# Layer 0 of a two-layer graph network: exponentials copied next to the messages, two products of 256 and 265 columns per tile in place of 512 and 9

## The chip, the cores and the metric

The kernel runs on one core of one Trainium2 chip. The metric is the device time of one execution in microseconds (us). Two executions are compared by their medians; a lower time is better.

## The reference, cut to what matters

There are 6250 nodes with 512 features, and 100000 edges sorted by their target node. Targets are drawn as 6250·u², so low node numbers have many edges and high ones few. Both layers are a layer norm, a ReLU, a graph layer and a residual. Only layer 0's aggregation is touched by the change:

```python
h = leaky_relu(feat @ W.T + b).reshape(N, 8, 64)          # 8 heads of 64
e = leaky_relu(e_src[src] + e_dst[dst])                     # one number per edge and head
ex = exp(e - segment_max(e, dst)[dst])
s = segment_sum(ex, dst)
msg = h[src] * (ex / s[dst] * dist)[:, :, None]
out = segment_sum(msg, dst).reshape(N, 512)
```

The kernel sums the messages without the division, sums `ex` beside them, and divides a node's sum afterwards. A ninth column of ones next to the eight exponentials gives the number of edges of a node, which layer 1 uses. Layer 1 sums the gathered rows of the nodes' features, multiplies by two weight matrices and normalises.

## The kernel before, in words

The kernel has stages. First, dense work on the nodes (features times weights, the tables `h_tab` and `es_tab` in memory), then the terms of each edge, the maximum over each node's edges and the exponentials. Then comes layer 0's aggregation, "the stage" in this text, from about 775 to 1862 us of the span. After it layer 1's aggregation runs, with the same shape of loop, from about 1872 us to the end.

Edges lie in tiles of 128, two tiles make a pair, and there are 392 pairs. Nodes lie in 49 node tiles of 128. For each node tile d, the engines walk over the pairs `lo` to `hi` that hold its edges. A pair that holds edges of two node tiles is multiplied for both: the pair `hi` of a node tile is the pair `lo` of the next. So a node tile of n new pairs has n + 1 steps on TensorE. The first node tiles have 15 and more pairs, the last ones 4.

The stage's work of one pair u:

- GpSimd (POOL) starts two indirect DMAs (line 666) that gather the 128 source rows of each tile, 2 KB each, from `h_tab` into `g_ring`, a ring of 8 pairs. It waits until ScalarE has placed the indices (`idx_ring`, line 750) and until the slot's old content has been used by VectorE (`msg0`) and ScalarE (`msg_act0`).
- The SyncE queue (line 576) passes the landing of a pair on to the others as `in0`.
- VectorE (DVE) builds a one-hot matrix for each tile (`oh_rest`, or `oh_first` for the first pair of a node tile; line 1467), 128 edges by 128 nodes, and multiplies the gathered rows by the edges' factors `coef` (`weigh`, line 1631): 12 of the pair's 16 head blocks of 64 columns in one instruction. The result lies in `msg`, a ring of 5 pairs.
- ScalarE (ACT) does the other 4 head blocks, the last four of the pair's second tile, in four activations of 64 columns (`weigh_act`, line 773). It also copies the indices of a later pair (line 750).
- TensorE (PE) multiplies, for each tile, the one-hot matrix with the 512 message columns (line 1090) into one PSUM bank and with the 9 columns of `ex_buf` (line 1092) into another (`add0`). Both are full float32 products, which the trace shows as two matmul records with two weight loads each. A product of a tile ends with a signal that lets VectorE overwrite the one-hot matrix.

Within a pair's step the order on VectorE is one-hot a, one-hot b, messages of the next pair but one; one-hot a waits for the product a of the pair before, one-hot b for its product b. ScalarE's loop body is the index copy and then `weigh_act` for a pair two ahead of TensorE's.

Once per node tile VectorE takes the nine sums of the node tile before (lines 1652 and 1655, `r9` and `rr`), ScalarE divides the sums (`normalise0`: the copy of line 782 and the eight activations of line 785, which wait for `rr`), VectorE adds the residual and takes moments, and ScalarE normalises (line 797) and starts three DMAs (lines 791, 800, 812). Node tiles are written in a loop of two bodies, one for even and one for odd d, and the first and last ones are written out.

Layer 1's aggregation has the same gathers (line 666) and its own products (line 1126: `ex_buf` and `coef` as the high and low part, 512 columns each, in the float32 form that has one record per product), and products of the node tiles with the weights (lines 1161 and 1170, full float32, 512 columns).

## Time and profile before

| | |
|---|---|
| median of three runs | 3071.42 us (3067.85 to 3073.43) |
| the profiled execution | 3073.95 us, of which the span is 3072.1 us |
| busy, share of the span | PE 83%, DVE 72%, POOL 66%, PEld 51%, ACT 50% |
| line 666, gathers | 1568 DMAs, 1614.1 us busy |
| line 1090, 512 message columns | 1560 records, 855.8 us busy |
| line 1092, 9 columns | 1560 records, 222.7 us busy |
| line 773, ScalarE's messages | 1572 activations, 418.3 us busy |
| line 1631, VectorE's messages | 393 instructions, 377.5 us busy |
| mean granted TensorE clock | 0.932 |

Times in the rows are microseconds from the start of the span, durations of single instructions nanoseconds where the row has whole numbers. PEld is TensorE's weight load, and "q" after an engine's name is its sequencer. "issue" is time in which an engine waited for nothing that the profile shows, such as address arithmetic in its sequencer. Matmul records have modelled ends and overlap, so the distance between the starts of two records is read rather than their duration. Busy shares are means over stages with different limits.

### The profile page before, as it was taken

To read this page: it belongs to the slowest core of one execution; us is meant where nothing else is said; L and a number is where in the kernel's file an instruction comes from. 1 tells how busy PE (TensorE), PEld (TensorE's weight loads), DVE (VectorE), ACT (ScalarE), POOL (GpSimd) and SP (SyncE) were. 2 spreads that over 40 slices of the span, in tenths; PEclk is the share of its full clock that TensorE was granted. 3 is DMA by queue.
4 is the path that set the end of the run, shared out by engine and by line. 5 is a ranking of instruction groups with operands and counts; after the bars stand their busy time and mean duration, and the time that the engine had idled before them with its cause. 6 is when DMAs were issued, how large, how long until landed. Compare 5 with 4: busy or idle time off the path is not lost.

```text
span 3072.1 us, 73991 instructions
## 1 busy us (share of the span) xinstructions
PE 2562.9 (83%) x12252; PEld 1560.2 (51%) x12253; DVE 2221.4 (72%) x4830; ACT 1541.6 (50%) x4149; POOL 2041.6 (66%) x1976
## 2 busy tenths in 40 slices
PE   6887999982899999999999895767778888888887
PEld 3334889971455555555555453444444444445544
DVE  7785877889656666666666776666778777777775
ACT  2332000012555555555666665666677676666664
POOL 3455777761777777777777764777777766665551
PEclk9997999985999999999999997567899999999999
DMA  4554555531777777777787775777777776666663
GB/s 115 135 146 117 161 162 158 160 83 35 220 207 206 222 214 223 224 229 233 237 240 232 229 230 166 202 200 214 215 225 233 226 223 206 198 214 196 201 198 99
DMA packets 239590, 586.18 MB, mean 191 GB/s; under 512 B 66566, under 2 KB 66567, under 8 KB 239420
## 3 DMA queue, kind: packets, MB, share of 16 engines
q0 software_dynamic: 134848, 412.37, 47.1%
q10 hardware_dynamic: 71124, 148.93, 14.6%
q1 hardware_dynamic: 33576, 24.43, 2.9%
q8 instruction: 14, 0.23, 0.0%
q14 instruction: 28, 0.23, 0.0%
HBM read 532.07 MB, written 52.54 MB: 190 GB/s over the span
## 4 chain that ended last, share of the span: by engine, by line
PE 44%; issue 16%; DVE 14%; DMA 11%; DVEq 5%; POOL 4%; ACT 3%; ACTq 2%; POOLq 0%; SPq 0%
PE banks L1090 10%; PE banks L1126 9%; DMA g_ring<-h_tab,idx_ring 9%; PE banks L1033 6%; PE banks L1161 6%; PE banks L1170 5%; POOL g_ring L666 4%; PE banks L984 2%; DMA xt<-x 2%; DVE st L1235 1%; PE banks L1019 1%; PE banks L1092 1%; DVE edf L1506 1%; PE banks L1030 1%; DVE ohr_rest L1467 1%
## 5 line engine op out<-in xcount | busy, mean ns | idle before, releaser
L666 POOL DMA_INDIRECT g_ring<-h_tab,idx_ring x1568 | 1614.1, 1029 | 724.2 <-issue 417.3
L1090 PE MATMUL banks<-msg,oh_rest 128*128 x1560 | 855.8, 638 | 71.9 <-DVE oh_rest L1467 49.1
L773 ACT ACTIVATE msg<-g_ring,coef (+1 forms) x1572 | 418.3, 336 | 279.2 <-SPq L576 165.7
L1126 PE MATMUL banks<-ex_buf,ohr_rest 128*128 x780 | 412.4, 529 | 162.9 <-DVE ohr_rest L1467 162.0
L850 ACT ACTIVATE ex_buf<-g_ring (+1 forms) x393 | 415.3, 1057 | 167.2 <-SPq L582 126.1
L1092 PEld LDWEIGHTS banks<-ex_buf,oh_rest 128*128 128x128 f32 x1560 | 296.6, 190 | 373.5 <-issue 373.5
L1631 DVE TENSOR_TENSOR msg<-g_ring,coef (+1 forms) x393 | 377.5, 961 | 135.9 <-SPq L576 85.3
L1467 DVE TENSOR_SCALAR oh_rest<-iod,dst_e 128x128 f32<-128x128 f32 x780 | 236.2, 312 | 217.5 <-PE banks L1092 184.8
L647 POOL DMA_INDIRECT es_r<-es_tab,st_i x294 | 295.9, 1006 | 107.6 <-issue 87.4
L1709 DVE TENSOR_TENSOR coef<-g_ring,ex_buf (+1 forms) x393 | 272.0, 692 | 120.4 <-ACT banks L853 90.0
L1126 PE MATMUL banks<-coef,ohr_rest 128*128 x780 | 338.3, 434 | 0.0
L1126 PEld LDWEIGHTS banks<-ex_buf,ohr_rest 128*128 128x128 f32 x780 | 164.0, 210 | 329.3 <-issue 308.8
L1467 DVE TENSOR_SCALAR ohr_rest<-iod,dst_e 128x128 fp32r<-128x128 f32 x780 | 218.6, 312 | 150.6 <-PE banks L1126 111.6
L1033 PE MATMUL banks<-es,g_ring 128*128 128x200 bf16 x2940 | 300.3, 250 | 0.0
L1090 PEld LDWEIGHTS banks<-msg,oh_rest 128*128 128x128 f32 x1560 | 235.2, 190 | 88.2 <-issue 86.7
L1711 DVE TENSOR_TENSOR coef<-g_ring,banks (+1 forms) x393 | 267.0, 679 | 0.0
L1033 PEld LDWEIGHTS banks<-es,g_ring 128*128 128x128 bf16 x2940 | 259.8, 98 | 0.4
L853 ACT ACTIVATE banks<-g_ring (+1 forms) x393 | 230.7, 587 | 46.5 <-DVE coef L1711 46.0
L750 ACT COPY idx_ring<-src_e (+1 forms) x801 | 146.0, 184 | 157.9 <-issue 73.1
L1092 PE MATMUL banks<-ex_buf,oh_rest 128*128 x1560 | 222.7, 215 | 0.0
L745 ACT COPY ex_buf<-edf 128x512 f32<-128x512 f32 (+1 forms) x13 | 8.2, 632 | 400.7 <-DVE edf L1550 400.6
L1126 PEld LDWEIGHTS banks<-coef,ohr_rest 128*128 128x128 f32 x780 | 168.2, 216 | 43.3 <-issue 22.5
(199 smaller groups left out, 3196.4 us busy)
## 6 DMA issues: line engine op xcount, KB each, us to landing
ex_buf<-node_tab ACTq DMA_DIRECT2D x49, 512.0 KB
g_ring<-h_tab,idx_ring POOLq DMA_INDIRECT x1568, 3.8
xt<-x ACTq DMA_DIRECT2D x94, 256.0 KB, 3.4
ex_buf<-low_rows ACTq DMA_DIRECT2D x49, 320.0 KB
scan<-block_rows ACTq DMA_DIRECT2D x49, 320.0 KB
h_tab<-ho SPq DMA_DIRECT2D x49, 256.0 KB, 3.0
x_tab<-hn ACTq DMA_DIRECT2D x49, 256.0 KB, 4.6
h_tab<-ho ACTq DMA_DIRECT2D x49, 256.0 KB, 3.6
```

What stands on the lines that cost most here:

```text
L647: pool.indirect_dma_start(es_r[k][:, c * HEADS:(c + 1) * HEADS], None, es_tab, bass.IndirectOffsetOnAxis(ap=st_i[k][:, c:c + 1], axis=0)). ...
L666: pool.indirect_dma_start(g_ring[:, k * GW + t * DIM:k * GW + (t + 1) * DIM], None, table, bass.IndirectOffsetOnAxis(ap=idx_ring[:, 2 * m ...
L773: last = act.activation(msg[:, bass.ds((u % WEIGHED) * GW + col, HEAD_DIM)], g_ring[:, bass.ds((u % RING) * GW + col, HEAD_DIM)], ACT.Copy ...
L850: act.activation(ring(hi_r, u, SPLIT, GW), ring(g_ring, u, RING, GW), ACT.Copy)
L1033: last = mm(o, ohv[k][q][:, edges], es3[:, (3 * q + m) * SPREAD:(3 * q + m + 1) * SPREAD], start=False, stop=(q == 1 and m == 2), skip_gro ...
L1090: mm(ps[k][:, :], one_hot[:, :], msg[:, bass.ds((u % WEIGHED) * GW + t * DIM, DIM)], start=start, stop=True, skip_group_check=True)
L1092: return mm(ps[2 + k][:, 0:EW], one_hot[:, :], ex_buf[:, bass.ds((2 * u + t) * EW, EW)], start=start, stop=True, skip_group_check=True)
L1126: last = mm(ps[k][:, :], one_hot[:, :], part[:, bass.ds((u % SPLIT) * GW + t * DIM, DIM)], start=start and part is hi_r, stop=True, skip_g ...
L1467: return ts(o, iod[k][:, :], dst_e[:, bass.ds(2 * u + t, 1)], None, ALU.is_equal)
L1631: tt(msg[:, bass.ds((u % WEIGHED) * GW, heads * HEAD_DIM)].rearrange("p (a e) -> p a e", e=HEAD_DIM), g_ring[:, bass.ds((u % RING) * GW, h ...
L1709: tt(lo_r[:, bass.ds(slot, DIM)], g_ring[:, bass.ds(raw, DIM)], hi_r[:, bass.ds(slot, DIM)].bitcast(F32), ALU.subtract)
L1711: tt(lo_r[:, bass.ds(slot + DIM, DIM)], g_ring[:, bass.ds(raw + DIM, DIM)], hi_p[:, bass.ds((u % 2) * DIM, DIM)], ALU.subtract).then_inc(l ...
```

## The change

`msg` gets a new layout: each of a pair's two tiles has 521 columns, 512 of messages and 9 for the exponentials and the one (`MT`), in place of 512. ScalarE copies the nine columns of both tiles from `ex_buf` into `msg` ahead of its activations. The second product of a tile then reads `msg` too. The products are split at column 256: the first takes columns 0 to 255 into the bank `ps[k]`, the second columns 256 to 520 (256 of messages and the nine) into the bank `ps[2 + k]`. The readers of the sums (lines 785 and 1652) follow the new place. The shares of VectorE and ScalarE stay 12 and 4 head blocks, but ScalarE's are now the last two heads of each tile, and VectorE's instruction covers the first six heads of each tile.

```diff
-        ex_buf = sb("ex_buf", [P, TILES * EW])
+        ex_buf = sb("ex_buf", [P, (TILES + 2) * EW])
...
-                for h in range(HEADS - ACT_HEADS, HEADS):
-                    col = DIM + h * HEAD_DIM
-                    last = act.activation(msg[:, bass.ds((u % WEIGHED) * GW + col, HEAD_DIM)],
-                                          g_ring[:, bass.ds((u % RING) * GW + col, HEAD_DIM)], ACT.Copy,
-                                          scale=coef[:, bass.ds((2 * u + 1) * HEADS + h, 1)])
+                act.copy(msg[:, bass.ds((u % WEIGHED) * 2 * MT, 2 * MT)].rearrange("p (t c) -> p t c", t=2)[:, :, DIM:MT],
+                         ex_buf[:, bass.ds(2 * u * EW, 2 * EW)].rearrange("p (t c) -> p t c", t=2))
+                for t in range(2):
+                    for h in range(HEADS - ACT_HEADS // 2, HEADS):
+                        last = act.activation(msg[:, bass.ds((u % WEIGHED) * 2 * MT + t * MT + h * HEAD_DIM, HEAD_DIM)],
+                                              g_ring[:, bass.ds((u % RING) * GW + t * DIM + h * HEAD_DIM, HEAD_DIM)],
+                                              ACT.Copy, scale=coef[:, bass.ds((2 * u + t) * HEADS + h, 1)])
...
-                    last = act.activation(hn[k][:, cols], ps[k][:, cols], ACT.Copy, scale=rr[k][:, h:h + 1])
+                    bank = ps[k] if h < HEADS // 2 else ps[2 + k]
+                    col = h % (HEADS // 2) * HEAD_DIM
+                    last = act.activation(hn[k][:, h * HEAD_DIM:(h + 1) * HEAD_DIM], bank[:, col:col + HEAD_DIM], ACT.Copy,
+                                          scale=rr[k][:, h:h + 1])
...
-                mm(ps[k][:, :], one_hot[:, :], msg[:, bass.ds((u % WEIGHED) * GW + t * DIM, DIM)],
+                at = (u % WEIGHED) * 2 * MT + t * MT
+                mm(ps[k][:, 0:HALF], one_hot[:, :], msg[:, bass.ds(at, HALF)],
                    start=start, stop=True, skip_group_check=True)
-                return mm(ps[2 + k][:, 0:EW], one_hot[:, :], ex_buf[:, bass.ds((2 * u + t) * EW, EW)],
+                return mm(ps[2 + k][:, 0:HALF + EW], one_hot[:, :], msg[:, bass.ds(at + HALF, HALF + EW)],
                           start=start, stop=True, skip_group_check=True)
...
-                heads = 2 * HEADS - ACT_HEADS
-                tt(msg[:, bass.ds((u % WEIGHED) * GW, heads * HEAD_DIM)].rearrange("p (a e) -> p a e", e=HEAD_DIM),
-                   g_ring[:, bass.ds((u % RING) * GW, heads * HEAD_DIM)].rearrange("p (a e) -> p a e", e=HEAD_DIM),
-                   coef[:, bass.ds(2 * u * HEADS, heads)].unsqueeze(2).to_broadcast([P, heads, HEAD_DIM]),
-                   ALU.mult).then_inc(msg0, 1)
+                heads = HEADS - ACT_HEADS // 2
+                width = heads * HEAD_DIM
+                tt(msg[:, bass.ds((u % WEIGHED) * 2 * MT, 2 * MT)].rearrange("p (t c) -> p t c", t=2)[:, :, 0:width]
+                   .rearrange("p t (a e) -> p t a e", e=HEAD_DIM),
+                   g_ring[:, bass.ds((u % RING) * GW, GW)].rearrange("p (t c) -> p t c", t=2)[:, :, 0:width]
+                   .rearrange("p t (a e) -> p t a e", e=HEAD_DIM),
+                   coef[:, bass.ds(2 * u * HEADS, 2 * HEADS)].rearrange("p (t a) -> p t a", t=2)[:, :, 0:heads]
+                   .unsqueeze(3).to_broadcast([P, 2, heads, HEAD_DIM]), ALU.mult).then_inc(msg0, 1)
...
-                ts(r9[k][:, :], ps[2 + k][:, 0:EW], 0.5, None, ALU.max).then_inc(f_r9, 1)
+                ts(r9[k][:, :], ps[2 + k][:, HALF:HALF + EW], 0.5, None, ALU.max).then_inc(f_r9, 1)
```

## Rows read from the trace of the kernel before

**Rows 1.** Busy time by stretches of 100 us; last columns: granted clock, DMA share, GB/s

```profile
core 0: us, PE busy (x) PEld busy (x) DVE busy (x) ACT busy (x) POOL busy (x), PEclk, DMA share, GB/s
900.00:1000.00 100.00, 92.55 (x324) 51.24 (x323) 62.43 (x129) 53.31 (x214) 76.54 (x78) 1.00 0.72 206
...
1400.00:1500.00 100.00, 91.26 (x327) 50.81 (x326) 69.15 (x165) 59.88 (x237) 77.73 (x74) 1.00 0.78 233
...
1900.00:2000.00 100.00, 73.25 (x157) 41.57 (x155) 67.82 (x156) 63.85 (x115) 76.51 (x77) 0.60 0.71 202
```

**Rows 2.** POOL's waits, 800 to 1400 us: total us, times, longest

```profile
POOL g_ring L666 <- issue: 116.7, 383, 0.3
POOL g_ring L666 <- DVE msg L1631: 9.1, 30, 0.3
POOL g_ring L666 <- ACT idx_ring L750: 7.3, 24, 0.3
POOL g_ring L666 <- ACT msg L773: 3.4, 11, 0.3
```

**Rows 3.** POOL's waits, 1410 to 1845 us

```profile
POOL g_ring L666 <- DVE msg L1631: 28.5, 31, 2.5
```

**Rows 4.** Two lines of ACT, 1410 to 1862.1 us: durations min/median/max, first and last start

```profile
L797 ACT ACTIVATE ho<-hn,nm,rs x31: 812/813/816, 1410.5 to 1852.0; 128x512 f32<-128x512 f32 x31
...
L750 ACTq FUSED_REGOPS  x304: 42/75/133, 1414.3 to 1860.6; - x152
L750 ACT COPY idx_ring<-src_e x152: 192/192/195, 1414.5 to 1860.7; - x152
```

**Rows 5.** ACT's wait for the divisors, 1410 to 1863 us

```profile
ACT rdeg L782 <- DVE rr L1655: 34.2, 30, 2.1
```

**Rows 6.** ACT in order of time, a late node tile: start, us, operation, [idle before]

```profile
1789.36 0.19 ACT L782 COPY rdeg<-rr 128x1 f32 x1 [0.58 <-DVE rr L1655]
1789.45 1.74 ACT L785 ACTIVATE hn<-banks,rr 128x64 f32<-128x64 f32 x8
...
1796.00 0.19 ACT L750 COPY idx_ring<-src_e  x1
1796.55 1.06 ACT L773 ACTIVATE msg<-g_ring,coef  x4 [0.35 <-issue]
1797.75 0.19 ACT L750 COPY idx_ring<-src_e  x1
```

**Rows 7.** ACT in order of time, the start of another node tile

```profile
1412.06 0.19 ACT L782 COPY rdeg<-rr 128x1 f32 x1 [0.75 <-ACT ho L797]
...
1414.52 0.19 ACT L750 COPY idx_ring<-src_e  x1 [0.44 <-issue]
...
1416.47 0.19 ACT L750 COPY idx_ring<-src_e  x1 [0.24 <-issue]
```

**Rows 8.** PE in order of time, products in the stage's loop

```profile
1503.66 1.10 PE L1090 MATMUL banks<-msg,oh_rest 128*128 x2
...
1504.74 1.10 PE L1090 MATMUL banks<-msg,oh_rest 128*128 x2
...
1505.88 1.12 PE L1090 MATMUL banks<-msg,oh_rest 128*128 x2
```

**Rows 9.** PE in order of time, layer 1: one record and one weight load each

```profile
2700.57 0.39 PE L1126 MATMUL banks<-coef,ohr_rest 128*128 x1
...
2701.03 0.39 PE L1126 MATMUL banks<-coef,ohr_rest 128*128 x1
2701.26 1.88 PE L1170 MATMUL banks<-scan,mT 128*128 128x512 f32 x4
```

**Rows 10.** DVE in order of time, the same steps as rows 8

```profile
1503.96 0.29 DVE L1467 TENSOR_SCALAR oh_rest<-iod,dst_e 128x128 f32<-128x128 f32 x1 [0.80 <-PE banks L1092]
1504.43 0.96 DVE L1631 TENSOR_TENSOR msg<-g_ring,coef  x1 [0.18 <-issue]
1505.31 0.28 DVE L1467 TENSOR_SCALAR oh_rest<-iod,dst_e 128x128 f32<-128x128 f32 x1
```

More of the change, by code:

```diff
@@ L51 @@
 EW = HEADS + 1
+MT = DIM + EW
+HALF = DIM // 2
 COUNT_STEPS, PLACE_STEPS = 8, 17
@@ L168, in gnn_kernel @@
             pass
-        with nc.sbuf_tensor("msg", [P, WEIGHED * GW], F32) as msg:
+        with nc.sbuf_tensor("msg", [P, WEIGHED * 2 * MT], F32) as msg:
             pass
@@ L225, in gnn_kernel @@
         ones_b = scan[0:96, spare + DIM // 2:spare + DIM // 2 + P // 2].bitcast(BF16)
-        ex3 = ex_buf[:, :].rearrange("p (t h) -> p t h", h=EW)
+        ex3 = ex_buf[:, 0:TILES * EW].rearrange("p (t h) -> p t h", h=EW)
         s_w = sem("s_w"); s_row = sem("s_row"); s_ec = sem("s_ec"); s_dist = sem("s_dist"); s_ds = sem("s_ds"); s_w1 = sem("s_w1")
@@ L783, in normalise0 @@
                 for h in range(HEADS):
-                    cols = slice(h * HEAD_DIM, (h + 1) * HEAD_DIM)
-                    last = act.activation(hn[k][:, cols], ps[k][:, cols], ACT.Copy, scale=rr[k][:, h:h + 1])
+                    bank = ps[k] if h < HEADS // 2 else ps[2 + k]
+                    col = h % (HEADS // 2) * HEAD_DIM
+                    last = act.activation(hn[k][:, h * HEAD_DIM:(h + 1) * HEAD_DIM], bank[:, col:col + HEAD_DIM], ACT.Copy,
+                                          scale=rr[k][:, h:h + 1])
                 last.then_inc(f_w, 1)
@@ L1524, in _ @@
             dve.memset(coef[:, TILES * HEADS:], 0.0)
+            dve.memset(ex_buf[:, TILES * EW:], 0.0)
             by_group = "p (c j h) -> p j c h"
```

## The prediction

> **What bounds the kernel now.** I read the busy times by stretches first, then each engine's waits in the stage, then the order of time. The change touches only layer 0's aggregation, some 1090 of 3072 us, so everything is decided there.
>
> By busy shares TensorE looks like the bound: 91 to 93% against POOL's 77% [rows 1]. The waits say otherwise. From 800 to 1400 us POOL starts 383 + 30 + 24 + 11 = 448 gathers, and ahead of each it is idle for 0.3 us, never longer, whoever is named [rows 2]. That 0.3 us is the queue's own step: POOL waits for nobody. Its pace is 600 / 448 = 1.34 us a gather, 2.68 us a pair; 74 starts in 100 us at 1400 give 2.70 [rows 1]. I take 2.72 for a pair in the middle. TensorE's high busy share in these 600 us is pace set by somebody else, and a faster product there only makes its waits longer.
>
> From 1410 us on this changes. POOL waits for VectorE's use of the ring 31 times, up to 2.5 us and 28.5 us in all [rows 3]; 31 times 0.3 us are its own step, so 19 us are true waits. The stretch from line 797's start at 1410.5 to its successor's at 1862.2 holds 31 node tiles and 152 pairs [rows 4] and takes 451.7 us, where POOL would need 152 x 2.72 = 413 us. What sets the pace is work per node tile, since a node tile now has only 4 to 6 new pairs.
>
> Two chains are near it. **TensorE and VectorE**: a tile's two products take 1504.74 - 1503.66 = 1.08 us, and a pair's two take 2.22 us at most (1503.66 to 1505.88) [rows 8], so this pace is 1.1 us a tile. VectorE's one-hot of 1503.96 is followed by the messages at 1504.43 and the next one-hot at 1505.31, and the product that needs that starts at 1505.88, hence 1.92 us after the first one-hot [rows 8, 10]. **ScalarE**: in the odd node tiles a pair takes 1797.75 - 1796.00 = 1.75 us with no wait in it [rows 6], in the even ones 1416.47 - 1414.52 = 1.95 us at most [rows 7]. It waits for the divisors 30 times, 34.2 us [rows 5]. The least such idle time is 0.58 us in one body of the loop and 0.75 us in the other [rows 6, 7], together 30 x 0.665 = 20 us that are no wait. So ScalarE truly waits some 14 us of 451.7: it needs 437.5 us, or 14.1 us for a node tile, of which 0.45 us a node tile are all its slack. ScalarE is busy 60% by the page's measure and almost never free, as its sequencer's address arithmetic lies between its instructions.
>
> **What the change does, part by part.**
>
> *Products.* Four records with four weight loads stay. The columns stay too (256 + 265 = 512 + 9 = 521, streamed twice). What goes is the exposed weight loads: 9-column records are over before the next weights are in. The nearest price for short records back to back is layer 1's: one record and one load every (2701.26 - 2700.57) / 3 = 0.23 us [rows 9]. Full float32 records of 512 columns come every (1.88 - 0.59) / 3 = 0.43 us, where 0.59 is the last one's own duration (an estimate from the four merged records) [rows 9], so half the columns would stream in 0.215 us. A tile then takes 4 x 0.23 = 0.92 us, between 4 x 0.217 = 0.87 (loads hidden) and 1.08 (nothing gained). I take 0.92, as the loads are the same 128 x 128 float32. It saves 0.16 us per tile, about 880 tile products, 140 us of TensorE's time. On the path it is worth far less. Before 1410 us POOL is the bound, so nothing. After it, with two products for each of 152 + 31 steps, at most 366 x 0.16 = 59 us, and the loop through VectorE takes some of that back: its 1.92 us from one-hot to product do not shrink. Even so that chain falls to some 400 to 415 us and leaves the top.
>
> *The copy on ScalarE*, 392 times. It stands ahead of the four activations whose end signals the pair. ScalarE's queue behind it: the activations (TensorE waits for them, POOL's ring too), the next index copy (POOL waits for it), and at the end of a node tile normalisation and its DMAs. The trace has no such copy. Nearest is the index copy: 192 ns and two register operations of 75 ns in the sequencer for its two moving addresses [rows 4]. Engine time is not added in full, because instructions overlap: after the copy at 1789.36 the next activation starts 0.09 us later [rows 6]. So I take 2 x 0.075 + 0.09 = 0.24, less a little shared address work: **0.23 us a pair**. From below it is 0.09 us (addresses all shared with the activation behind it), from above 0.40 us (a whole gap as of 0.35 us before the activations [rows 6], and a little for addresses that now differ by tile).
>
> *The four activations* keep their number and size; two have another tile's offset: nothing, covered in the bound above. *VectorE's product* covers the same 768 columns in two strips, 0.96 us before [rows 10]: nothing; 5% either way would be 0.05 us a pair on an engine with slack. *Reading the sums* from two banks: the same eight activations. *One more memset* before the stage: one small VectorE instruction, under 0.3 us. *Waits*: no semaphore is added. The first tile's product now also needs ScalarE's part, but TensorE already waited for both before a pair's first product. Gathers, index copies and the SyncE queue keep their order.
>
> **The sum.** From 1410.5 us ScalarE needs 437.5 + 152 x 0.23 = 472.5 us, against 413 for POOL and at most 415 for the TensorE chain. So ScalarE becomes the bound, and its waits of 14 us vanish or nearly so: by the time it asks for the divisors, TensorE has long caught up during ScalarE's own work per node tile, (437.5 - 152 x 1.83) / 31 = 5.1 us with 1.83 as the mean of the two bodies' pairs. The stretch goes from 451.7 to 472.5 us: +20.8. Before it, ScalarE needs 7 x 2.06 + 5.1 = 19.5 us for a node tile of 7 pairs, where POOL needs 19.0; node tiles of 8 and more are POOL's. That adds some 0 to 2 us for the handful of such node tiles. At the stage's end TensorE's last steps are shorter by a microsecond, which cancels it. Layer 1 is untouched. The profiled execution of 3073.95 us would be 3094.8; it stands 2.5 us above the median, so the median 3071.42 becomes **3092**.
>
> **The rivals.**
>
> *ScalarE pays more.* If each activation of the other tile needs fresh addresses, 0.40 us a pair: 437.5 + 61 = 498 us in the late stretch (+47), and node tiles of up to 10 pairs become ScalarE's, some +7 more: about 3125. For it: ScalarE's pace is set by address arithmetic, which the edit rearranges. Against: number of activations is unchanged.
>
> *Faster: TensorE's chain was the bound and the copy is hidden.* Mechanism: the copy's addresses are shared and it costs 0.09 us. Then ScalarE needs 437.5 + 14 = 451, the same as now, and if the shorter products also shorten the VectorE steps between node tiles, POOL comes closer to its 413. With a copy of nearly nothing it is 437.5, -14 us: 3057. It decides at 14 / 152 = 0.09 us a pair: below that the change gains. For it: today's critical chain runs through lines 1090 and 1467, and 19 us of POOL's waits are there to be had. Against: the index copy shows two register operations.
>
> *Same.* A copy of 0.09 to 0.13 us uses up just what the released waits give: 3068 to 3077. The Trainium skill ("Perfetto Trace Analysis", Optimizing Scalar/DVE Operations) gives about 93 ns of data-access overhead for a ScalarE instruction on SBUF; with 15 ns for 18 columns, as an estimate from that page, the copy would cost 0.11 us. By that the late stretch would be 454 us and the total 3074. The rows speak for more, since ScalarE's pair of 1.75 us holds register operations that its engine does not see.
>
> *The products don't get faster, or the clock falls.* If the halves still expose their loads (1.08 us), ScalarE's 0.23 comes on top of the present waits: +35 us, 3106. The clock is the other way to that: in layer 1's first stretch the granted clock is 0.60 with TensorE busy 73% [rows 1], records there come at the lower level of 1.2 GHz part of the time, and after the change TensorE idles more while POOL sets the pace. A tile at half speed would take 1.84 us, 3.7 a pair against 2.68 of POOL's. Against: the columns streamed per microsecond stay what they are where POOL sets the pace, and layer 0 shows 1.00 throughout. By the Trainium skill ("TensorE: Matmul & The Clock Gate", HAM oscillation) idle gaps between bursts of matmuls bring the lower clock; that TensorE's idle shares grow here speaks for it.
>
> **How the numbers follow.** Forecast (ScalarE bound, copy 0.17 to 0.30 us, +10 to +32): 0.47, at 3092. ScalarE pays more: 0.13, at 3125. Faster: 0.18, at 3057. Same: 0.15. No faster products or a lower clock: 0.07, at 3106 or beyond. A measurement of this kernel can tell about 0.2% (6 us) from no change. Faster by more than that 0.19, within it 0.22 (the rival, some of the faster case and the forecast's low edge), slower 0.59. The range for 8 in 10 leaves out half of the dearest and half of the fastest: 3058 to 3118.
>
> **What would show it.** In the profile after: the new copy's line with its own register operations, and ScalarE's index copies in a late node tile 1.98 us apart in place of 1.75. The records of lines 1090 and 1092's successors start 0.23 us apart. TensorE's waits name ScalarE's messages in place of the one-hot; ScalarE's wait for the divisors falls from 34.2 us towards 20; POOL's true waits after 1410 us rise from 19 towards 40. Layer 1 takes its 1200 us as before. It is wrong if the index copies stand under 1.85 us apart, if ScalarE's waits stay while its work grows, or if POOL's pace of 2.7 us a pair itself moves, which 1% of would be 10 us.

## The result, and the profile after

The change makes the kernel faster. Eleven executions of each kernel gave a median of 3053.58 us after (3046.82 to 3061.64) against 3069.38 us before (3061.26 to 3074.75). The ratio is 0.9944, 95% interval 0.9932 to 0.9956, so 15.8 us are gone. The forecast was 3092 us with a range from 3058 to 3118: wrong in sign and outside the range.

The profiled execution after has a span of 3048.9 us. Busy times of the engines and the changed lines, from the page of the kernel after:

```profile
PE 2446.7 (80%) x12252; PEld 1634.2 (54%) x12253; DVE 2215.1 (73%) x4831; ACT 1623.7 (53%) x4542; POOL 2036.4 (67%) x1976
...
L1097 PE MATMUL banks<-msg,oh_rest 128*128 x1560 | 503.3, 404 | 158.9 <-DVE oh_rest L1474 81.6
...
L1099 PE MATMUL banks<-msg,oh_rest 128*128 x1560 | 476.0, 386 | 0.0
```

Line 1097 is the product of 256 columns and 1099 that of 265. TensorE keeps its 12252 records ([rows 8] show the old shape) and is idle 158.9 us ahead of line 1097. In order of time around 1500 us, where [rows 8] had one tile every 1.08 to 1.14 us:

```profile
1500.47 0.61 PE L1099 MATMUL banks<-msg,oh_rest 128*128 x2
1500.91 0.60 PE L1097 MATMUL banks<-msg,oh_rest 128*128 x2
1501.35 0.61 PE L1099 MATMUL banks<-msg,oh_rest 128*128 x2
1502.03 0.69 PE L1097 MATMUL banks<-msg,oh_rest 128*128 x2
```

Two halves that wait for nothing start 0.44 us apart, so a tile takes 1501.35 - 1500.47 = 0.88 us. The next tile starts 1.12 us after the one before it, as its product waits again (the pair of lines 1501.35 and 1502.03).

I split the stage at three starts of the normalisation (line 797 before, 803 after): the first, the 16th and the third from the last. From the first gather to the first of them is the start, the next 15 node tiles are the middle, and the 31 node tiles with 152 pairs up to the third from the last are late, the stretch of [rows 4]. What follows takes 6.25 us in both. Busy times by these three stretches, columns as in [rows 1]; the kernel before, then the kernel after:

```profile
755.60:1025.80 270.20, 243.17 (x854) 135.82 (x852) 171.52 (x343) 139.10 (x533) 205.74 (x204) 0.96 0.72 211
1025.80:1410.50 384.70, 352.22 (x1248) 196.29 (x1248) 252.75 (x574) 219.90 (x871) 298.54 (x283) 1.00 0.75 223
1410.50:1862.20 451.70, 410.75 (x1456) 228.47 (x1456) 314.25 (x764) 278.60 (x1101) 320.82 (x298) 1.00 0.76 228
```

```profile
749.40:1014.30 264.90, 213.27 (x853) 151.58 (x852) 162.59 (x343) 159.38 (x634) 203.01 (x204) 0.98 0.74 215
1014.30:1393.80 379.50, 313.67 (x1248) 224.07 (x1248) 251.16 (x575) 249.07 (x1012) 293.21 (x284) 1.00 0.76 226
1393.80:1839.20 445.40, 366.37 (x1456) 261.43 (x1456) 318.80 (x764) 310.66 (x1254) 321.27 (x298) 1.00 0.76 231
```

The second column is the length: 5.3 us gone in the start, 5.2 in the middle, 6.3 late, 16.8 in all. That is the 15.8 of the medians within a microsecond. Layer 1 is unchanged (1199.9 and 1199.8 us from its first gather to the end). In the profiled executions of the other kernels below, whose layer 1 is the same, it takes from 1189.3 to 1206.6 us, so a few microseconds between two spans say nothing, and stretches of the stage are compared instead. The first gather itself is 6.2 us earlier, in code that is the same; the other kernels of this study, with that code too, have it between 750.1 and 754.4 us, so it is no effect of the change. TensorE's granted clock stays at 2.4 GHz (1.00) in the middle and late.

Late, TensorE is busy 410.75 - 366.37 = 44.4 us less. Its waits there, in total us, times, longest; the kernel before, then after:

```profile
PE banks L1090 <- DVE oh_rest L1467: 22.0, 32, 0.8
PE banks L1090 <- issue: 11.2, 38, 0.7
PE banks L1090 <- ACT msg L773: 6.6, 11, 0.7
```

```profile
PE banks L1097 <- DVE oh_rest L1474: 40.2, 57, 1.2
PE banks L1097 <- issue: 28.1, 47, 0.9
PE banks L1097 <- DVE oh_first L1474: 8.1, 17, 0.9
```

Before, 410.8 busy and 39.8 waiting fill the 451.7 us; after, 366.4 and 76.4. So 36.6 of the 44.4 us came back as waits, most of them named for VectorE's one-hots. The other two engines' waits, late, in the kernel after:

```profile
POOL g_ring L668 <- DVE msg L1640: 15.9, 11, 2.5
```

```profile
ACT idx_ring L752 <- issue: 39.2, 124, 1.2
...
ACT rdeg L786 <- DVE rr L1666: 19.0, 29, 0.9
```

Against [rows 3] POOL waits 11 times in place of 31 and its true wait falls from 19 to 12.6 us. Against [rows 5] ScalarE's wait for the divisors falls from 34.2 to 19.0 us, about its least idle time for that many.

### The profile page after: what moved, and what is told of

It reads as the page before. It is cut to its first block, busy times and chain, and to the rows that moved or that the text cites. A ratio compares the mean times of both kernels' runs of the same rounds, so it can differ in the third digit from the quotient of the medians.

```text
span 3048.9 us, 74775 instructions
## 1 busy us (share of the span) xinstructions
PE 2446.7 (80%) x12252; PEld 1634.2 (54%) x12253; DVE 2215.1 (73%) x4831; ACT 1623.7 (53%) x4542; POOL 2036.4 (67%) x1976
## 4 chain that ended last, share of the span: by engine, by line
PE 42%; issue 17%; DVE 14%; DMA 11%; POOL 6%; DVEq 5%; ACT 4%; ACTq 2%; POOLq 0%; SPq 0%
PE banks L1133 10%; DMA g_ring<-h_tab,idx_ring 9%; PE banks L1039 6%; PE banks L1168 6%; POOL g_ring L668 6%; PE banks L1177 6%; PE banks L1097 4%; PE banks L1099 3%; PE banks L990 2%; DMA xt<-x 2%; PE banks L1025 1%; DVE st L1242 1%; DVE ohr_rest L1474 1%; PE banks L1036 1%; DVE edf L1513 1%
## 5 line engine op out<-in xcount | busy, mean ns | idle before, releaser
L668 POOL DMA_INDIRECT g_ring<-h_tab,idx_ring x1568 | 1609.2, 1026 | 710.0 <-issue 433.7
L1097 PE MATMUL banks<-msg,oh_rest 128*128 x1560 | 503.3, 404 | 158.9 <-DVE oh_rest L1474 81.6
L1099 PE MATMUL banks<-msg,oh_rest 128*128 x1560 | 476.0, 386 | 0.0
L1097 PEld LDWEIGHTS banks<-msg,oh_rest 128*128 128x128 f32 x1560 | 264.5, 189 | 340.9 <-issue 314.4
L1474 DVE TENSOR_SCALAR oh_rest<-iod,dst_e 128x128 f32<-128x128 f32 x780 | 228.2, 305 | 156.1 <-PE banks L1099 122.5
L1099 PEld LDWEIGHTS banks<-msg,oh_rest 128*128 128x128 f32 x1560 | 295.8, 190 | 42.1
L752 ACT COPY idx_ring<-src_e (+1 forms) x801 | 146.0, 184 | 152.4 <-issue 85.2
```

The source lines that it names most:

```text
L668: pool.indirect_dma_start(g_ring[:, k * GW + t * DIM:k * GW + (t + 1) * DIM], None, table, bass.IndirectOffsetOnAxis(ap=idx_ring[:, 2 * m ...
L1097: mm(ps[k][:, 0:HALF], one_hot[:, :], msg[:, bass.ds(at, HALF)], start=start, stop=True, skip_group_check=True)
L1099: return mm(ps[2 + k][:, 0:HALF + EW], one_hot[:, :], msg[:, bass.ds(at + HALF, HALF + EW)], start=start, stop=True, skip_group_check=True)
L1474: return ts(o, iod[k][:, :], dst_e[:, bass.ds(2 * u + t, 1)], None, ALU.is_equal)
```

## The experiments

All times are medians; the kernel before stood at 3066 to 3069 us in the same comparisons, and each ratio is to it. Stretches, waits and durations are from one profiled execution of each kernel. "After" is the changed kernel. Where an expectation names theories by letter, they are those that its own text sets out.

**One part at a time.** The first run keeps the copy and the layout and goes back to products of 512 and 9 columns:

```diff
-                mm(ps[k][:, 0:HALF], one_hot[:, :], msg[:, bass.ds(at, HALF)],
+                mm(ps[k][:, :], one_hot[:, :], msg[:, bass.ds(at, DIM)],
...
-                return mm(ps[2 + k][:, 0:HALF + EW], one_hot[:, :], msg[:, bass.ds(at + HALF, HALF + EW)],
+                return mm(ps[2 + k][:, 0:EW], one_hot[:, :], msg[:, bass.ds(at + DIM, EW)],
```

> The changed kernel with the products of 512 and 9 columns as before, both read from the new msg layout, so the copy and the new shares of the heads are there without the split. Theory A (the gain comes from the shorter products, the copy costs 0.15 us in one of the loop's two bodies and next to nothing in the other): no faster than the kernel before, 3069 to 3080, with tile products 1.08 us apart again. Theory B (the gain has another source, such as ScalarE's new shares of the heads or the place of the code): about 3054.

Measured: 3075.68 us, ratio 1.0023 (1.0008 to 1.0038). The copy and the layout alone cost 3075.68 - 3069.38 = 6.3 us; the split is worth 3075.68 - 3053.58 = 22.1 us. Its stage is 7.8 us longer than before. Against after, its start is 5.2 us longer, its middle 6.4 and late 13.0 (270.1, 385.9 and 458.4 us).

The second keeps the split and leaves out the copy, with the columns beside the messages set to 1.0 once (the divisors are then edge counts):

```diff
-                act.copy(msg[:, bass.ds((u % WEIGHED) * 2 * MT, 2 * MT)].rearrange("p (t c) -> p t c", t=2)[:, :, DIM:MT],
-                         ex_buf[:, bass.ds(2 * u * EW, 2 * EW)].rearrange("p (t c) -> p t c", t=2))
...
+            dve.memset(msg[:, :].rearrange("p (t c) -> p t c", c=MT)[:, :, DIM:MT], 1.0)
```

> The changed kernel without ScalarE's copy of the exponentials: the nine columns of msg hold ones, written once before the stage, so the divisors and the output are not the reference's; the products keep their 256 and 265 columns. Theory A (after about 1400 us ScalarE sets the pace of the changed kernel, and the copy is on that path): ScalarE's pair falls from 1.90 us to about 1.75 us, the late 31 node tiles with 152 pairs go from 445 to about 425 us, and the kernel takes about 3036 us against 3054. Theory B (the pace is set by TensorE and VectorE or by the gathers, the copy is hidden): 3050 to 3056, and ScalarE only waits longer.

Measured: 3047.85 us, ratio 0.9931 (0.9913 to 0.9949). That lies between the two expectations, 5.7 us below after by the medians, but the intervals of the two ratios overlap, and in the profiled executions the stage is 1089.1 us against 1089.8 after: late 3.3 us shorter (442.1), the start 1.5 and the middle 1.1 longer. So with the new products the copy costs little, and its price in the whole is not clear of noise. With the old ones copy and layout cost 6.3 us, and the split gives 22.

The third does the copy twice, the second time into a buffer that nobody reads:

```diff
+                act.copy(spare_ex[:, bass.ds((u % WEIGHED) * 2 * EW, 2 * EW)].rearrange("p (t c) -> p t c", t=2),
+                         ex_buf[:, bass.ds(2 * u * EW, 2 * EW)].rearrange("p (t c) -> p t c", t=2))
```

> The changed kernel with a second copy of the same 18 columns per pair on ScalarE, into a spare buffer. Theory A (ScalarE sets the pace late): each such copy costs some 0.2 us a pair, so the late 152 pairs cost 30 us more and some node tiles of 7 pairs become ScalarE's too: 3085 to 3095. Theory B (copy hidden): under 3060.

Measured: 3060.37 us, ratio 0.9975 (0.9961 to 0.9990), 6.8 us above after. Far below what I had expected: ScalarE carries 392 more copies, and the stage is 8.6 us longer than after. The late stretch is 449.4 us, still under the 451.7 of before. ScalarE in order of time in late node tiles, the kernel after and then this one:

```profile
1786.21 0.19 ACT L752 COPY idx_ring<-src_e  x1 [0.15 <-issue]
1786.61 0.21 ACT L773 COPY msg<-ex_buf  x1 [0.21 <-PE banks L1099]
1786.89 1.06 ACT L777 ACTIVATE msg<-g_ring,coef  x4
1788.11 0.19 ACT L752 COPY idx_ring<-src_e  x1 [0.15 <-issue]
```

```profile
1796.94 0.19 ACT L753 COPY idx_ring<-src_e  x1 [0.15 <-issue]
1797.34 0.21 ACT L774 COPY msg<-ex_buf  x1 [0.21 <-issue]
1797.45 0.20 ACT L776 COPY spare_ex<-ex_buf  x1
1797.73 1.07 ACT L780 ACTIVATE msg<-g_ring,coef  x4
1798.95 0.19 ACT L753 COPY idx_ring<-src_e  x1 [0.15 <-issue]
```

A pair is 1.90 us after the change where [rows 6] had 1.75. In the other body of the loop the median over the late stretch was 1.90 before and is 1.91 after. So the change costs ScalarE 0.16 and 0.01 us a pair, 0.08 on average. Without the copy the two bodies take 1.77 and 1.92 us, which puts the copy itself at 0.06 on average, and the second copy costs 0.10 more (2.01). The gap of 0.35 us ahead of the activations in [rows 6] has become 0.21 ahead of the copy and 0.07 behind its end (1786.89 - 1786.61 - 0.21).

The fourth gives the copy to VectorE, ahead of its messages:

```diff
+                copy(msg[:, bass.ds((u % WEIGHED) * 2 * MT, 2 * MT)].rearrange("p (t c) -> p t c", t=2)[:, :, DIM:MT],
+                     ex_buf[:, bass.ds(2 * u * EW, 2 * EW)].rearrange("p (t c) -> p t c", t=2))
```

> The changed kernel with the copy on VectorE, ahead of its messages, in place of ScalarE. Theory A (ScalarE is the late bound, VectorE has slack): ScalarE's pair at 1.75 us, VectorE's step longer by 0.15 to 0.3 us; about 3040. Theory B (the step through VectorE from one-hot to product is just as late, or a float32 copy on VectorE holds up POOL's gathers): 3055 to 3080, with gathers of more than 1.05 us on average if it is POOL.

Measured: 3074.13 us, ratio 1.0012 (0.9998 to 1.0025). The 190 ns per pair eat the whole gain: 20.6 us by the medians, 15.0 in the stage, of which 6.7 in the start, 3.5 in the middle and 4.8 late (450.2 us). POOL waits 31 times for the messages again, 31.3 us. So this work is far dearer on VectorE than on ScalarE, and most of its price is paid early. Late it doesn't say which of the two is nearer to the bound: 0.19 us a pair more on VectorE cost 4.8 us, 0.10 more on ScalarE 4.0.

**Where the start and the middle gain.** With one gather per pair in place of two (the other tile's rows are left as they were), POOL's floor is gone. The edit, on the kernel before and on after:

```diff
-                    for t in range(2):
+                    for t in range(parts):
...
-            gathers(h_tab, g_in, idx0, (msg0, msg_act0))
+            gathers(h_tab, g_in, idx0, (msg0, msg_act0), 1)
```

> The kernel before with one gather per pair in layer 0 (after the first round of the ring), so half of layer 0's rows are stale and the output is not the reference's; POOL's work in the stage is halved and no longer its bound. It shows what TensorE, VectorE and ScalarE need by themselves with the products of 512 and 9 columns. Theory A (the gathers set the pace up to about 1400 us, the chain of one-hot, products and messages after it): the stage, 1117 us before, falls by 60 to 120 us, with two products per pair 2.16 to 2.3 us apart; the late 152 pairs, 451.7 us before, hardly gain (440 to 450). Theory B (something else sets the early pace): less than 30 us gained.

> The changed kernel with one gather per pair in layer 0, as in the run on the kernel before (half of the rows stale). Theory A: with POOL's bound gone the shorter products show in full in the early stretch too: 0.1 to 0.2 us per tile product on about 880 products less VectorE's part of the loop, 50 to 120 us faster than the same run on the kernel before, against 16 us with all gathers. Theory B (products are not the early limit even without the gathers, ScalarE is): within 20 us of the same run on the kernel before.

Measured: before with half the gathers 3031.77 us, ratio 0.9893 (0.9865 to 0.9922); after with half 2994.05, 0.9763 (0.9735 to 0.9792). Without the floor the change would be worth 37.7 us in place of 15.8. Half the gathers take 26.0 us off the start and 17.7 off the middle of the kernel before, and nothing late (452.6 against 451.7); of the kernel after 34.0, 22.3 and 1.6. So the gathers set the pace before 1410 us, as the forecast had it, and don't late. And behind them, early, the TensorE chain stood only 44 us away before the change (26.0 + 17.7; from 760 to 1000 us VectorE then waits 62.8 us for TensorE's products).

Yet the gathers themselves became shorter. POOL's gathers of the middle stretch: count, busy us, mean ns, idle before; in turn the kernel before, the old products with the copy, and after:

```profile
L666 POOL DMA_INDIRECT g_ring<-h_tab,idx_ring x283 | 299.3, 1058 | 86.3 <-issue 71.0 <-ACT idx_ring L750 6.4 <-DVE msg L1631 5.8
```

```profile
L668 POOL DMA_INDIRECT g_ring<-h_tab,idx_ring x283 | 300.8, 1063 | 86.3 <-issue 70.1 <-DVE msg L1638 7.9 <-ACT idx_ring L752 5.2
```

```profile
L668 POOL DMA_INDIRECT g_ring<-h_tab,idx_ring x284 | 294.9, 1038 | 86.6 <-issue 77.1 <-ACT idx_ring L752 5.8 <-DVE msg L1640 2.7
```

The idle time is 0.305 us a gather in all three: nobody is waited for. The mean falls from 1058 to 1038 ns, 284 x 0.020 = 5.7 us, which is the middle's gain. The three kernels with the old products show 1058 to 1063 ns, those with the new ones and messages of 963 ns 1038 to 1054. What lengthens a gather was then the question. One candidate was TensorE's slow first products, behind which the start queues up. The stage's first products, before and after:

```profile
776.57 2.07 PE L1090 MATMUL banks<-msg,oh_first 128*128 x2 [7.88 <-DVE oh_first L1467]
...
782.94 1.10 PE L1090 MATMUL banks<-msg,oh_rest 128*128 x2
```

```profile
769.81 1.21 PE L1097 MATMUL banks<-msg,oh_first 128*128 x2 [7.40 <-ACT msg L777]
...
773.08 0.60 PE L1097 MATMUL banks<-msg,oh_rest 128*128 x2
```

In both kernels TensorE has been idle for over 7 us and begins at the lower clock of 1.2 GHz: before, 0.50 of full speed is granted from 776.1 to 782.1 us and 1.00 from 783; after, 0.53 from 769.9 to 772.9 and 1.00 behind that. Three tiles, 6.4 us, pass that way before, two tiles, 3.3 us, after. Then TensorE is busy 10.00 of 10 us from 780 to 830 us in the kernel before and works off a backlog, and POOL, with the ring full, truly waits 2.6 us at 786.6. After, it doesn't. So six float32 products were put ahead of the stage in the kernel before, meant to have TensorE at the upper clock when it begins:

```diff
+            for q in range(6):
+                mm(ps[4][:, :], ident[:, :], row_b0[:, :], start=True, stop=True)
```

> The kernel before with six full float32 products of 512 columns into an unused bank on TensorE just before the stage, while it would wait for the first messages. Theory A (5 of the change's 16 us come from the stage's start, where the granted clock is at its lower level for the first products, the backlog of them fills the ring and the first 64 gathers take 90 us in place of 85): with TensorE's clock up at the start the first 64 gathers take about 85 us and the kernel 3064 to 3067 in place of 3069. Theory B (the start plays no part, or the six products delay the stage): 3069 or more.

Measured: 3068.79 us, ratio 1.0021 (1.0005 to 1.0038). The stage's first products in this run:

```profile
773.35 2.07 PE L1092 MATMUL banks<-msg,oh_first 128*128 x2 [2.23 <-DVE oh_first L1469]
...
777.20 1.10 PE L1092 MATMUL banks<-msg,oh_rest 128*128 x2
```

The six products reach the upper clock (1.00 from 767.4 to 770.4 us), but after 2.23 us of idle time the stage begins at 0.50 again (773.4 to 776.4). The slow part is two tiles, 3.9 us, in place of three, and POOL's true wait is 0.6 us in place of 2.6. The first 64 gathers take 88.0 us, 2.3 less than before (90.3), where after takes 85.2. The kernel gains nothing. So a slow beginning shortened by 2.5 us is not seen in the total; what a beginning wholly at the upper clock would be worth, this run does not show.

**What lengthens a gather.** In order of time, messages on VectorE and gathers on POOL in the middle, of the kernel before and of the kernel after:

```profile
1301.76 0.96 DVE L1631 TENSOR_TENSOR msg<-g_ring,coef  x1
1301.95 1.59 POOL L666 DMA_INDIRECT g_ring<-h_tab,idx_ring  x1 [0.30 <-ACT msg L773]
...
1303.84 0.95 POOL L666 DMA_INDIRECT g_ring<-h_tab,idx_ring  x1 [0.30 <-ACT msg L773]
```

```profile
1304.54 0.96 DVE L1640 TENSOR_TENSOR msg<-g_ring,coef  x1 [0.41 <-issue]
1304.85 1.46 POOL L668 DMA_INDIRECT g_ring<-h_tab,idx_ring  x1 [0.31 <-issue]
```

The gather of 1301.95 starts while messages run, and it ends at 1303.54, 0.82 us after their end (1302.72). The one of 1303.84 meets no messages and takes 0.95 us. The one of 1304.85 ends 0.81 us after its messages' end (1305.50). This holds in the whole middle stretch: each gather that starts at least 0.1 us into the messages, with more than 0.15 us of them to come (73 before, 70 after), ends 0.81 to 0.83 us after them. In both kernels 282 gathers start in the middle. Before, 92 of them start while messages run and take 1270 ns on average; after, 106 do, but later in the messages, and take 1169 ns. The others take 954 and 961 ns. Beyond the 946 ns of an undisturbed gather the 92 spend 29.9 us and the 106 spend 23.6. That is 6.3 us less, and the others spend about 1 us more, where the stretch is 5.2 us shorter. The same sum is 30.9 us in the run with the old products, whose middle takes 385.9 us.

That leads to two levers: how long the messages are, and where in them a gather falls. VectorE's messages take 6 of the 8 heads. In the next run they take 4, and two heads of each tile are zero:

```diff
                 heads = HEADS - ACT_HEADS // 2
+                heads = 4
```

> The changed kernel with VectorE's messages cut from six heads of each tile to four (the two others are zeros written once, so the output is not the reference's): its instruction takes 0.33 us less. Theory A (late, the changed kernel's pace is the loop VectorE one-hot, messages, one-hot, product, of which the instruction is a part, with ScalarE close behind): the late stretch falls from 445 to 425 to 437 us, where ScalarE and the gathers hold it; about 3040. Theory B (ScalarE sets the late pace): no change, 3050 to 3056.

Measured: 3019.2 us, ratio 0.9856 (0.9833 to 0.9879), more than expected. VectorE's messages and POOL's gathers from 800 to 1840 us, and then the same two of the next run:

```profile
L1642 DVE TENSOR_TENSOR msg<-g_ring,coef x378 | 262.7, 695 | 178.4 <-SPq L578 118.6 <-issue 58.6
...
L668 POOL DMA_INDIRECT g_ring<-h_tab,idx_ring x763 | 753.8, 988 | 287.7 <-issue 199.6 <-ACT idx_ring L752 39.9 <-DMA h_tab<-ho 30.5
```

The mean gather is 988 ns against 1043 of after (779.4 us for 747) with messages of 963 ns. In the middle it is 995 against 1038 with the same idle time, and that stretch is 12.3 us shorter (367.2): 284 x 0.043. The gathers held up by messages lose 12.6 us there in place of 23.6. The next run goes the other way with nothing left out: ScalarE takes one head of each tile in place of two, VectorE seven.

```diff
-ACT_HEADS = 4
+ACT_HEADS = 2
```

> The changed kernel with one head of each tile on ScalarE in place of two, and seven on VectorE in place of six: two activations of 0.24 us go from ScalarE's pair, and VectorE's messages take about 0.16 us more. Theory A (VectorE's loop sets the late pace and its messages lengthen POOL's gathers; ScalarE has slack in spite of the copy): slower, 3068 to 3085, late stretch 452 to 465 us, gathers of 1.02 us on average between the 64th and 320th in place of 1.00. Theory B (the prediction's: ScalarE sets the late pace): faster, 3030 to 3045.

```profile
L1640 DVE TENSOR_TENSOR msg<-g_ring,coef x379 | 415.8, 1097 | 190.1 <-SPq L578 131.7 <-issue 58.0
...
L668 POOL DMA_INDIRECT g_ring<-h_tab,idx_ring x751 | 796.3, 1060 | 230.9 <-issue 166.6 <-ACT msg L777 24.7 <-DVE msg L1640 23.1
```

Measured: 3050.59 us, ratio 0.9951 (0.9932 to 0.9970), the same as after; neither theory had that. It is the sum of two effects. With messages of 1097 ns the gathers take 1060 ns, the start is 7.3 us longer and the middle 3.3, and in the middle the gathers held up lose 26.9 us in place of 23.6. The mean alone would prove little, as kernels with messages of 963 ns reach 1061 ns too, by where the gathers fall. Late it is 436.8 us, 8.6 shorter, and POOL's true waits fall from 12.6 to 2.1 us. ScalarE's load does matter late.

The messages read two inputs in SBUF, the one-hots one input and a scalar. To see whether the one-hots matter too, their input was put into PSUM:

```diff
-                ts(iod[k][:, :], iota_f[:, :], first_f[:, bass.ds(d, 1)], None, ALU.add).then_inc(numbers, 1)
+                ts(numbers_of[0][k][:, :], iota_f[:, :], first_f[:, bass.ds(d, 1)], None, ALU.add).then_inc(numbers, 1)
...
-                return ts(o, iod[k][:, :], dst_e[:, bass.ds(2 * u + t, 1)], None, ALU.is_equal)
+                return ts(o, numbers_of[0][k][:, :], dst_e[:, bass.ds(2 * u + t, 1)], None, ALU.is_equal)
```

> The changed kernel with the node numbers, VectorE's input for layer 0's one-hot matrices, in PSUM in place of SBUF; nothing else. Theory A (the gathers' own durations, 0.95 us at least and 1.00 to 1.08 on average, are lengthened by VectorE instructions that work from SBUF to SBUF, the one-hots among them): gathers 0.96 to 1.00 us on average up to the 512th, the stage 10 to 35 us shorter, 3020 to 3045. Theory B (the one-hots don't touch the gathers, or the PSUM input makes them slower): 3050 to 3065, gathers as in the changed kernel.

Measured: 3060.09 us, ratio 0.9977 (0.9963 to 0.9991). The gathers' mean is 1044 ns from 800 to 1840 us, as after (1043); the one-hots went from 305 to 347 ns, and the kernel is 6.5 us above after. The one-hots hardly lengthen the gathers: those of the middle that start during one take 956 ns on average after (44 of them, 1006 at most) and 945 here (77, 951 at most).

**A better split of the heads.** If VectorE's messages cost early and ScalarE's activations late, the share should follow the stage: two heads of each tile on ScalarE for node tiles 0 to 15, one from 16 on. Nothing is left out.

```diff
+            with eng.Fori(peeled // 2, 8) as j:
+                body(2 * j, 0, 4)
+                body(2 * j + 1, 1, 4)
+            with eng.Fori(8, NT // 2 - 1) as j:
+                body(2 * j, 0, 2)
+                body(2 * j + 1, 1, 2)
...
-                    for h in range(HEADS - ACT_HEADS // 2, HEADS):
+                    for h in range(HEADS - n // 2, HEADS):
```

> The changed kernel with its shares of the heads changing on the way: ScalarE has two heads of each tile up to node tile 15 (as in the changed kernel) and one from node tile 16 on (as in the run with one head). Theory A (early, the gathers' pace suffers from VectorE's longer messages; late, from about 7 pairs a node tile on, ScalarE's length counts and the gathers can be reached): the first part like the changed kernel (645 us from the first gather to the late 31 node tiles), the late stretch like the run with one head (437 us), the kernel 3040 to 3048. Theory B (the late gain of the run with one head belongs to how it enters the late stretch, with a full ring or not, or to the place of its code): 3050 to 3056.

Measured: 3039.68 us, ratio 0.9918 (0.9900 to 0.9936), 13.9 us below after by the medians and the best of all that compute the whole. The intervals of the two ratios just touch (0.9936 and 0.9932), and its profiled stage is 9.8 us shorter than after's. Its late stretch:

```profile
1396.60:1831.70 435.10, 366.35 (x1456) 261.42 (x1456) 330.62 (x763) 238.38 (x949) 324.67 (x299) 1.00 0.77 236
```

The start and the middle, 266.0 and 378.9 us, are those of after; the late stretch is that of one head per tile: 435.1 with ScalarE busy 238 in place of 311 us. A last run gives ScalarE three heads of each tile in the first four node tiles besides:

```diff
-                body(d, d % 2, 4 if d < 4 else 4)
+                body(d, d % 2, 6 if d < 4 else 4)
```

> As the run before this, and ScalarE has three heads of each tile in the first four node tiles (some 110 pairs), VectorE five. Theory A (VectorE's messages lengthen the gathers, and ScalarE's pair of some 2.4 us is still under the gathers' 2.6 us): the first 64 gathers 82 to 85 us in place of 85 to 86, gathers there 0.98 to 1.00 us on average, the kernel 2 to 6 us under the run before. Theory B (ScalarE becomes the bound at the start): 0 to 15 us over it.

Measured: 3042.75 us, ratio 0.9924 (0.9911 to 0.9938), no difference from the run before that these intervals can tell. The first 64 gathers are shorter (1017 ns against 1037) and wait 1.7 us more.

## Why the prediction was wrong, point by point

*The products (0.92 us a tile, from 0.87 to 1.08).* Right; 0.88 us where nothing is waited for, and TensorE is busy 113 us less in the three stretches (1006.1 to 893.3). The loads of the shorter halves are all but hidden.

*"Before 1410 us POOL is the bound, so nothing."* The first half holds: half the gathers shorten that part by 44 us. The second failed: 10.5 of the 16.8 us are gained there. I took the pace of the gathers for a constant of the kernel. POOL "waits for nobody" and still becomes faster when a gather's own duration falls, 1058 to 1038 ns in the middle; in the start the true wait (2.6 us) goes, and the first 64 gathers take 1026 ns on average in place of 1066. The list of what would make the forecast wrong had this case, "if POOL's pace of 2.7 us a pair itself moves", but no rival and no chance. That VectorE's messages hold gathers up is shown gather by gather, and by the run with 695 ns. That quicker products move the gathers to a later place in the messages is shown too (92 with 1270 ns, 106 with 1169). Why they do so is only argued: TensorE holds VectorE up less (between 800 and 1840 us its one-hots wait 172.1 us for products before and 114.3 after). No run here tests it.

*The copy (0.23 us a pair, from 0.09 to 0.40).* Mis-sized: 0.08 on average with all that the change does to ScalarE, 0.06 by itself, below even my lower end. I priced the operation with the whole address arithmetic of the index copy, while the gap ahead of the activations was there already and the copy moved into it: 0.35 us fell to 0.21. The price of 0.11 us that the forecast worked out, as an estimate, from the overhead in the Trainium skill ("Perfetto Trace Analysis", Optimizing Scalar/DVE Operations) came nearer than the one from my rows: the second copy alone measures 0.10.

*"ScalarE truly waits some 14 us of 451.7: it needs 437.5 us."* This step fails most, and with it the sum of 472.5. I counted only the wait that names a releaser, for the divisors. There is a second one. Its end can be seen only by setting two engines side by side: `x_tab`'s DMA stands right behind the square root in ScalarE's queue, and the square root waits for VectorE's moments (`mv`). A late node tile, all engines in order of time, of the kernel before and of the one with two copies:

```profile
1789.36 0.19 ACT L782 COPY rdeg<-rr 128x1 f32 x1 [0.58 <-DVE rr L1655]
...
1790.57 0.18 DVE L1238 BATCH_NORM_AGGREGATE mv<-st 128x2 f32<-128x6 f32 x1
...
1790.93 0.34 ACTq L791 DMA_DIRECT2D x_tab<-hn  x1
...
1792.48 0.19 ACT L750 COPY idx_ring<-src_e  x1 [1.10 <-issue]
```

```profile
1790.14 0.19 ACT L789 COPY rdeg<-rr 128x1 f32 x1 [0.74 <-ACT ho L806]
...
1790.95 0.18 DVE L1248 BATCH_NORM_AGGREGATE mv<-st 128x2 f32<-128x6 f32 x1 [0.15 <-DVE st L1245]
...
1791.32 0.34 ACTq L800 DMA_DIRECT2D x_tab<-hn  x1
...
1792.88 0.19 ACT L753 COPY idx_ring<-src_e  x1 [0.73 <-SPq L579]
```

The DMA is issued 0.18 us after the moments' end in the one (1790.93 against 1790.75) and 0.19 in the other, and within 0.19 us of it in each of the late node tiles of both kernels. From `rdeg` to the next index copy the one takes 3.12 us here and the other 2.74; over the late node tiles the medians are 3.19 and 2.67. What shrinks is all ahead of the DMA: from it to the index copy both take 1.55 to 1.56. So at least 31 x 0.52 = 16 us of what I had booked as ScalarE's work was a wait, shown as "issue" on line 750. With the 14 that is 30 us of slack, and the copy asks for 152 x 0.08 = 12. Even my own 0.23 (35 us) would have gone over it by 5 us, not by 20.8. The copy isn't free for all that: with the old products it costs 6.3 us of the whole, and late 3.3 us with the new ones. Where in a node tile these are paid no run here tells.

*"TensorE chain falls to some 400 to 415 us."* Failed: that chain holds 445. Its loop runs through VectorE, and 36.6 of 44.4 us saved came back as waits. "Leaves the top" was the opposite of what happened; before the change it filled 450.6 of 451.7 us and it is still among the last. No single engine is the bound late: with 0.10 us more per pair on ScalarE the stretch grows by 4.0 us out of 15, with 0.06 less it shrinks by 3.3, with 0.44 less and 0.13 more on VectorE by 8.6, with 0.27 less on VectorE by 11.7.

*Waits named ahead.* Divisors towards 20 us: 19.0, right. POOL's true waits towards 40: wrong, 12.6. TensorE's waits at ScalarE's messages: wrong, they name the one-hots. Index copies 1.98 us apart: 1.90. Under 1.85 would have spoken against me; it stood between, and its other body had not moved at all. VectorE's product in two strips: right, 961 and 963 ns. Layer 1: right. The clock in layer 0: right in the middle and late, 1.00; at the start 0.96 before and 0.98 after, as the first products run at 0.50 in both kernels.

*The rivals.* The one for faster had the sign and two of its parts (a cheap copy, VectorE's steps between node tiles), at 3057. Its point of decision, 0.09 us a pair, held for the price, but not for the slack behind it: two copies, 0.18 us a pair, still gave 3060.37. I gave it 0.18. That 3057 lies near 3053.58 is luck in good part: the rival counted 14 us late and nothing early, and what came is 6.3 us late and 10.5 early.

## What to carry to other kernels

Put the idle time of an engine down as work only after looking, at each wait in its code, at when the other engine was done: an idle time marked "issue" can be a wait, and here some 16 us of it was. Ahead of an engine that waits for nobody, ask what sets the duration of its instruction, since a change elsewhere can move that. And when the share of two engines in the same work is free, set it by stretch: early VectorE's time costs, late ScalarE's, and one constant can't serve both (13.9 us by the medians here, 9.8 in the stage).

## What the hardware showed that I had not expected

VectorE's messages, which read two tensors in SBUF, hold up POOL's indirect gathers. A gather that starts well inside them ends some 0.82 us after their end, whatever their length (695, 963 or 1097 ns); most that meet none take 946 to 949 ns. So the mean depends on the length of the messages and on where in them the gathers fall: with 963 ns it is 1058 ns before and 1038 after in the middle, with 695 ns it is 995. The one-hots, with one tensor input, lengthen a gather by 0.07 us at most (1017 ns). By the Trainium skill ("SBUF — State Buffer", Who interferes with whom) a VectorE instruction with two SBUF inputs contends with a GpSimd instruction that reads SBUF, as its second input comes through the shared read interface. The traces agree for this pair of instructions; the gather takes its indices from `idx_ring`, which lies in SBUF.

A float32 product of 512 columns and one of 9 take 1.08 us together, 256 and 265 columns take 0.88, with the same four records and columns. And a small copy on ScalarE costs 0.14 us in one loop body and nothing in the other of the same loop (1.77 and 1.92 us a pair without it, 1.91 in both with it).
